# An eight-core block of four gated layers: another order of the front, the ternary passes and the key transposes

## What was changed

It reorders work on all engines of the layers before the experts.

- Front: both halves of the values are turned (`turn_values`) and copied before the scores; `score(1)` waits for both copies. `weight_sums(0)` comes after `gather(0)`. TensorE gets two more filler matmuls at the start, one after `score(0)` and two in `score(2)`, and `weight_sums(1)` moves behind the transposes of `x1`.
- Ternary passes: the second half of `w2` has its magnitudes summed by VectorE (`abs_dve`), not by ScalarE. ScalarE takes `signs` of the second half of `w1` after the copy `xh1`, and the first half of `w3` is rounded and signed in two parts. VectorE computes the variance of `x1` before `w1`-index 1's sum (`inverse(1)`), and the mask after `xl1`.
- `gh_f`: the second half is copied by VectorE. The keys' projection goes to another bank, is copied out by VectorE and squared by GpSimd; ScalarE spreads the values into `vz`.
- Attention: `spread_keys(0)` and `turn_keys(0)` come before the queries, and VectorE makes both parts of `xr2`.
- Before the experts: 6 filler matmuls where there were 8, 1 where there were 2, and `xr3` is copied half by ScalarE, half by VectorE.

The diff, without the semaphore declarations and most context:

```diff
@@ -223,7 +223,7 @@
         OUT_BANK, V0_BANK, V1_BANK = 4, 4, 5
-        T_BANK, SUM_BANK, K_BANK, V_BANK = 5, 6, 0, 3
+        T_BANK, SUM_BANK, K_BANK, V_BANK = 5, 6, 5, 3
         LN2_BANKS, LN3_BANKS = (7, 4), (6, 7)
@@ -368,11 +369,11 @@
-            def units(w, h):
+            def units(w, h, cols):
...
                 pool.wait_ge(s_ffn[w][h], 16)
-                a = wraw[w][:, half_of(w, h)]
+                a = wraw[w][:, cols]
                 nc.gpsimd.tensor_scalar(a, a, inv[:, w:w + 1], ROUND, ALU.mult, ALU.add).then_inc(units_pool, 1)
@@ -386,13 +387,15 @@
             last.then_inc(vz_ones, 1)
-            units(0, 0)
-            units(1, 0)
+            units(0, 0, half_of(0, 0))
             rsqrt(1, 2)
-            pool.wait_ge(conv_done, 1)
+            for c0, c1 in HPARTS:
+                units(1, 0, slice(c0, c1))
             nc.gpsimd.memset(gg_s[:, HE:SDB * P], 0.0).then_inc(pads_set, 1)
             nc.gpsimd.memset(g[:, HID:HB * P], 0.0).then_inc(g_pad, 1)
-            units(2, 1)
+            units(2, 1, half_of(2, 1))
+            pool.wait_ge(k_taken, 1)
+            nc.gpsimd.tensor_tensor(ksq, kraw, kraw, ALU.mult).then_inc(ksq_done, 1)
             rsqrt(3, 3)
@@ -404,6 +407,9 @@
+            act.wait_ge(vT_done, 2)
+            nc.scalar.copy(vbd[:, KB_FIRST:], ps[:, V1_BANK, 0:NB * P - KB_FIRST]).then_inc(v_ready, 1)
             def magnitudes(w, h):
@@ -413,26 +419,24 @@
             nc.scalar.activation(tgate, gates, ACT.Tanh).then_inc(tg_ready, 1)
-            act.wait_ge(vT_done, 2)
-            nc.scalar.copy(vbd[:, KB_FIRST:], ps[:, V1_BANK, 0:NB * P - KB_FIRST]).then_inc(v_ready, 1)
             magnitudes(1, 0)
-            magnitudes(1, 1)
-            def signs(w, h):
-                nc.scalar.activation(tern[w][:, half_of(w, h)], wraw[w][:, half_of(w, h)], ACT.Sign, bias=unround).then_inc(signs_done, 1)
+            def signs(w, cols):
+                nc.scalar.activation(tern[w][:, cols], wraw[w][:, cols], ACT.Sign, bias=unround).then_inc(signs_done, 1)
...
             act.wait_ge(units_pool, 1)
-            signs(0, 0)
-            act.wait_ge(units_dve, 1)
-            signs(0, 1)
+            signs(0, half_of(0, 0))
+            magnitudes(1, 1)
             act.wait_ge(xcT_done, 1)
             nc.scalar.copy(xh1, two(T_BANK)).then_inc(xh1_done, 1)
+            act.wait_ge(units_dve, 1)
+            signs(0, half_of(0, 1))
             magnitudes(2, 0)
-            act.wait_ge(units_pool, 2)
-            signs(1, 0)
-            magnitudes(2, 1)
+            for i, (c0, c1) in enumerate(HPARTS):
+                act.wait_ge(units_pool, 2 + i)
+                signs(1, slice(c0, c1))
             act.wait_ge(rs1_ready, 1)
@@ -440,25 +444,25 @@
             act.wait_ge(units_dve, 2)
-            signs(2, 0)
-            act.wait_ge(kproj_done, 1)
-            nc.scalar.activation(ksq, ps[:, K_BANK, 0:D], ACT.Square).then_inc(ksq_done, 1)
+            signs(2, half_of(2, 0))
             half = HB // 2
-            for i in range(2):
-                act.wait_ge(gT_done, i + 1)
-                nc.scalar.copy(gh_f[:, half * i:half * (i + 1), :],
-                               ps[:, 6 + i, 0:half * P].rearrange("p (j t) -> p j t", j=half)).then_inc(gh_done, 1)
-            act.wait_ge(units_pool, 3)
-            signs(2, 1)
-            nc.scalar.copy(kraw, ps[:, K_BANK, 0:D]).then_inc(k_taken, 1)
+            act.wait_ge(gT_done, 1)
+            nc.scalar.copy(gh_f[:, 0:half, :], ps[:, 6, 0:half * P].rearrange("p (j t) -> p j t", j=half)).then_inc(gh_done, 1)
+            act.wait_ge(units_pool, 4)
+            signs(2, half_of(2, 1))
             nc.scalar.preload_act_table_set("natural_log_exp_and_others")
...
             nc.scalar.activation(nry, nrv, ACT.Exp, scale=-0.5).then_inc(krs_done, 1)
-            act.wait_ge(xcT_done, 2)
-            nc.scalar.copy(xr2[:, 0, :], ps[:, LN2_BANKS[0], 0:P]).then_inc(xr2_act, 1)
+            act.wait_ge(vz_ones, 1)
+            act.wait_ge(vproj_done, 1)
+            v = ps[:, V_BANK, 0:D].rearrange("p (g j d) -> p g j d", j=4, d=AD)
+            for r in range(VS):
+                last = nc.scalar.copy(vz.rearrange("p (g j) c -> p g j c", j=4)[:, r:PIECES_A:VS, :, VW * r:VW * r + AD],
+                                      v[:, r:PIECES_A:VS])
+            last.then_inc(v_taken, 1)
             for c in range(KD):
@@ -472,9 +476,8 @@
             nc.scalar.preload_act_table_set("silu_and_others")
-            for k in range(KD):
-                act.wait_ge(xcT_done, 3 + k)
-                nc.scalar.copy(xr3[:, k, :], ps[:, LN3_BANKS[k], 0:P]).then_inc(xr3_done, 1)
+            act.wait_ge(xcT_done, 3)
+            nc.scalar.copy(xr3[:, 0, :], ps[:, LN3_BANKS[0], 0:P]).then_inc(xr3_act, 1)
             act.wait_ge(rs3_ready, 1)
@@ -610,15 +613,18 @@
             nc.vector.bn_stats(stats[1], x1).then_inc(stats_done, 1)
-            inverse(1)
-            below_mask(1)
             aggregate(1)
             variance(1).then_inc(var_ready, 1)
+            inverse(1)
             dve.wait_ge(xh1_done, 1)
             nc.vector.tensor_tensor(xl1, two(T_BANK), xh1.bitcast(F32), ALU.subtract).then_inc(xl1_done, 1)
+            below_mask(1)
             ternary_high(1)
...
             nc.vector.tensor_scalar(rs1, rstd[1], mean(0), None, ALU.mult).then_inc(rs1_ready, 1)
+            dve.wait_ge(s_ffn[2][1], 16)
+            nc.vector.tensor_reduce(asum[:, 2, 1:2], wraw[2][:, half_of(2, 1)], AX.X, ALU.add,
+                                    apply_absolute_value=True).then_inc(abs_dve, 1)
             nc.vector.tensor_scalar(fs_a, rstd[1], mean(1), tgate[:, 2:3], ALU.mult, ALU.mult).then_inc(fs_ready, 1)
@@ -630,31 +636,24 @@
                 nc.vector.tensor_tensor(g[:, c0:c1], ps[:, 2 * i + 1, 0:c1 - c0], sil[:, c0:c1], ALU.mult).then_inc(g_ready, 1)
-            dve.wait_ge(ksq_done, 1)
-            nc.vector.tensor_reduce(nss, ksq.rearrange("p (h d) -> p h d", d=AD), AX.X, ALU.add).then_inc(kss_done, 1)
+            dve.wait_ge(kproj_done, 1)
+            nc.vector.tensor_copy(kraw, ps[:, K_BANK, 0:D]).then_inc(k_taken, 1)
             half = HB // 2
+            dve.wait_ge(gT_done, 2)
+            nc.vector.tensor_copy(gh_f[:, half:, :], ps[:, 7, 0:half * P].rearrange("p (j t) -> p j t", j=half)).then_inc(gh_dve, 1)
             for i in range(2):
-                dve.wait_ge(gh_done, i + 1)
+                dve.wait_ge((gh_done, gh_dve)[i], 1)
                 nc.vector.tensor_tensor(gl_f[:, half * i:half * (i + 1), :],
...
                                         gh_f[:, half * i:half * (i + 1), :].bitcast(F32), ALU.subtract).then_inc(gl_done, 1)
-            dve.wait_ge(vz_ones, 1)
-            dve.wait_ge(vproj_done, 1)
-            v = ps[:, V_BANK, 0:D].rearrange("p (g j d) -> p g j d", j=4, d=AD)
-            for r in range(VS):
-                last = nc.vector.tensor_copy(vz.rearrange("p (g j) c -> p g j c", j=4)[:, r:PIECES_A:VS, :, VW * r:VW * r + AD],
-                                             v[:, r:PIECES_A:VS])
-            last.then_inc(v_taken, 1)
+            dve.wait_ge(ksq_done, 1)
+            nc.vector.tensor_reduce(nss, ksq.rearrange("p (h d) -> p h d", d=AD), AX.X, ALU.add).then_inc(kss_done, 1)
             dve.wait_ge(s_pack, 16)
...
             center(2, x2)
-            nc.vector.bn_stats(stats[2], x2).then_inc(stats_done, 1)
-            dve.wait_ge(xcT_done, 2)
-            nc.vector.tensor_copy(xr2[:, 1, :], ps[:, LN2_BANKS[1], 0:P]).then_inc(xr2_dve, 1)
             def spread_keys(c):
@@ -668,9 +667,13 @@
             dve.wait_ge(krs_done, 1)
-            dve.wait_ge(k_taken, 1)
             dve.wait_ge(kz_zero, 1)
             spread_keys(0)
+            nc.vector.bn_stats(stats[2], x2).then_inc(stats_done, 1)
+            dve.wait_ge(xcT_done, 2)
+            for k in range(KD):
+                nc.vector.tensor_copy(xr2[:, k, :], ps[:, LN2_BANKS[k], 0:P]).then_inc(xr2_dve, 1)
             aggregate(2)
@@ -712,6 +715,8 @@
             nc.vector.bn_stats(stats[3], x3).then_inc(stats_done, 1)
+            dve.wait_ge(xcT_done, 4)
+            nc.vector.tensor_copy(xr3[:, 1, :], ps[:, LN3_BANKS[1], 0:P]).then_inc(xr3_dve, 1)
             aggregate(3)
@@ -780,13 +785,16 @@
-            def score(i):
+            def score(i, beside=0):
...
                                                 start=True, stop=True, tile_position=(SB * n, 0), skip_group_check=True)
+                c0 = sum(WIDTHS[slice(*BATCHES[i])])
+                for _ in range(beside):
+                    last = nc.tensor.matmul(ps[:, BATCH_BANK[i], c0:BANK], ones, ones[:, 0:BANK - c0], start=True, stop=True)
                 last.then_inc(conv_scored, 1)
@@ -800,7 +808,11 @@
             def weight_sums(w):
-                pe.wait_ge(abs_done, 2 * (w + 1))
+                if w == 2:
+                    pe.wait_ge(abs_done, 5)
+                    pe.wait_ge(abs_dve, 1)
+                else:
```

(79 more changed lines are left out.)

## The computation

```python
x = x + tanh(g_xattn[0]) * conv_mixer(ctx, ctx, layernorm(x), ssm_kernel, D)   # heads of 8, causal convolution over 256 positions
x = x + tanh(g_ffn[0])   * ternary_ffn(layernorm(x), w1, w3, w2)               # hidden 682
x = x + tanh(g_xattn[1]) * attention(layernorm(x), ctx, Wq, Wk, Wv)            # 32 heads of 8, RMS-normed q and k
x = x + tanh(g_ffn[1])   * moe(layernorm(x), gate_w, gate_b, shared, routed)   # 16 experts, top 4, hidden 176

def ternary_quant(w):
    s = mean(abs(w))
    return clip(round(w / s), -1, 1) * s
def ternary_ffn(x, w1, w3, w2):
    return (silu(x @ w1q.T) * (x @ w3q.T)) @ w2q.T
```

## Where the time went without the edit

| | |
|---|---|
| median of 3 runs | 78.48 us (77.58 to 79.09) |
| the profiled execution | 78.34 us |
| its spans | 73.8 to 76.6 us over the cores, core 1 the longest |
| granted TensorE clock, mean of the span | 1.000 on cores 0, 3, 5 and 7; 0.977 or 0.978 on cores 1, 2, 4 and 6 |
| spans of cores 0, 3, 5, 7 | 73.8, 73.9, 74.9, 74.7 us |
| spans of cores 1, 2, 4, 6 | 76.6, 75.8, 75.4, 75.1 us |
| busy on core 1 | PE 89%, ACT 49%, DVE 45%, POOL 12% |

### One profiled run, no edit

How to read it: one execution, slowest core, us unless ns; L and a number is a source line. 1 busy time by engine, 2 the same in 40 slices (tenths; PEclk the granted TensorE clock), 3 DMA queues, 4 the chain that set the end, 5 groups by cost and what they waited for, 6 DMA issues and landing times.

```text
span 76.6 us, 1435 instructions; the slowest of 8 cores (73.8 to 76.6 us)
## 1 busy us (share of the span) xinstructions
PE 68.4 (89%) x549; PEld 53.0 (69%) x549; DVE 34.8 (45%) x102; ACT 37.8 (49%) x79; POOL 9.3 (12%) x27
## 2 busy tenths in 40 slices
PE   4979167999998989799999999999999999999960
PEld 4966065597876969687596656768686767689830
DVE  0160399939677686600781872222250404152020
ACT  6043057389969963699641436251534334336100
POOL 6150430404842000000002000000000000000000
PEclk9999997589999999999999999999999999999999
DMA  0979999999999999999999941000000000000002
GB/s 6 208 124 280 259 300 269 366 318 316 345 353 332 355 327 333 342 329 338 350 295 347 322 168 48 0 0 0 0 9 0 0 0 0 0 0 0 0 0 69
DMA packets 3174, 13.60 MB, mean 178 GB/s; under 512 B 480, under 2 KB 864, under 8 KB 2400
## 3 DMA queue, kind: packets, MB, share of 16 engines
q1 hardware_dynamic: 3168, 13.52, 55.5%
HBM read 13.39 MB, written 0.13 MB: 177 GB/s over the span
## 4 chain that ended last, share of the span: by engine, by line
PE 75%; DMA 9%; DVE 8%; issue 2%; ACT 2%; SPq 1%; DVEq 0%
PE ps L1003 27%; PE ps L1027 14%; DMA lags<-in_lags 9%; PE ps L774 5%; PE ps L797 5%; PE ps L1017 4%; PE ps L847 3%; PE ps L946 3%; PE ps L936 3%; DVE weighed_s L561 2%; PE ps L890 2%; PE ps L913 1%; DVE weighed_s L556 1%; PE ps L899 1%; PE ps L811 1%
## 5 line engine op out<-in xcount | busy, mean ns | idle before, releaser
L1003 PE MATMUL ps<-wpair,xr 128*128 128x352 f32 (+1 forms) x64 | 20.2, 461 | 0.0
L1003 PEld LDWEIGHTS ps<-wpair,xr 128*128 128x128 f32 x64 | 11.6, 190 | 5.4
L774 PE MATMUL ps<-ones 128*128 128x128 f32 x60 | 10.1, 323 | 1.0 <-DVE ones L589 1.0
L1027 PE MATMUL ps<-wpair,gt 128*128 128x256 f32 x44 | 10.8, 379 | 0.0
L774 PEld LDWEIGHTS ps<-ones 128*128 128x128 f32 x60 | 9.2, 234 | 1.0 <-DVE ones L589 1.0
L1027 PEld LDWEIGHTS ps<-wpair,gt 128*128 128x128 f32 x44 | 8.2, 190 | 2.0
L496 ACT ACTIVATE sg<-pr,rs3sq 128x352 f32<-128x352 f32 x8 | 4.7, 589 | 7.7 <-DVE pr L731 7.7
L731 DVE TENSOR_TENSOR pr<-ps,s 128x352 f32<-128x352 f32 x8 | 4.2, 525 | 9.4 <-PE ps L1003 9.4
L741 DVE TENSOR_TENSOR gg<-sg,prob 128x352 f32<-128x352 f32 x8 | 4.2, 525 | 7.0 <-ACT sg L496 6.9
L409 ACT ACTIVATE tern<-wf 128x682 fp32r<-128x682 f32 (+1 forms) x6 | 4.8, 796 | 4.9 <-DMA wf<-in_w 4.9
L506 ACT COPY gt<-ps 128x384 f32<-128x384 f32 (+1 forms) x8 | 3.6, 451 | 5.9 <-PE ps L1017 5.9
(11 more groups left out here) (142 smaller groups left out, 92.2 us busy)
## 6 DMA issues: line engine op xcount, KB each, us to landing
wpair<-in_pairs SPq DMA_DIRECT2D x6, 1088.0 KB, 25.8
wf<-in_w SPq DMA_DIRECT2D x4, 341.0 KB, 9.1
wpair<-in_pairs SPq DMA_DIRECT2D x1, 976.0 KB, 14.6
wpair<-in_pairs SPq DMA_DIRECT2D x1, 960.0 KB, 25.2
wf<-in_w SPq DMA_DIRECT2D x2, 384.0 KB, 11.5
ctxp<-in_wkv SPq DMA_DIRECT2D x1, 640.0 KB, 12.8
wshared<-in_shared SPq DMA_DIRECT2D x1, 608.0 KB, 30.7
lags<-in_lags SPq DMA_DIRECT2D x1, 576.0 KB, 7.1
```

Source lines behind the costliest of these rows:

```text
L774: nc.tensor.matmul(ps[:, bank, 0:cols].rearrange("p (r n) -> p r n", n=P), ones, ones.unsqueeze(1).broadcast_to([P, cols // P, P]), start= ...
L1003: last = nc.tensor.matmul(hbank(c, w)[:, 0:b.shape[1]], a, b, start=n == 0, stop=n == len(terms[w]) - 1)
L1027: last = nc.tensor.matmul(moe_acc, a, b, start=c == 0 and n == 0, stop=c == STEPS - 1 and n == len(terms) - 1, skip_group_check=True)
```

## Timing with the edit

Change in run time: +0.59%.

The changed kernel takes 78.12 us as the median of 20 runs (77.81 to 86.38), the kernel before 78.60 us in its own 20 (77.02 to 80.18). The ratio of after to before is 1.0059 with a 95% interval of 1.0032 to 1.0085: 0.6% slower. The two say different things because the ratio uses fast runs alone, those near the fastest of each kernel. The kernel before spreads over 3 us, while 18 of the changed kernel's 20 runs lie between 77.81 and 78.74 us. Both are within 1% of no change.

What follows compares the result with a forecast made beforehand. One chain through TensorE, VectorE and ScalarE, convolution to first expert, was the bound: minus 0.9 plus 0.9 minus 0.3 us with clock lost, near minus 1.5 where held; over the slowest core minus 0.9, 77.6 us, range 76.3 to 78.8.

Steps and rivals of the forecast that it cites:

- 0.9 us for certain in the front: Front: the second turn of values (0.67 us) and weight_sums (about 0.2) leave core 1's chain, saving 0.9 us.
- the new order alone as a gain of 0.3 us: Whole chain: minus 0.9 plus 0.9 minus 0.3 gives minus 0.3 us with the clock lost as before.
- the way to the other side: score(0) and score(1), behind turns and copies, delay the weighing; a core loses clock, VectorE's queue delays g 1 us: 79.2 us.
- Up to 1.5 us more if the clock holds: Gather's 64 products: 3.67 us at clock near 0.5, 2.17 at 1.0; extra work before them may hold the clock.
- minus 0.3 and minus 1.5: Forecast sums: minus 0.3 us with the clock lost as before, near minus 1.5 us where it holds.
- The ternary stage gives back 0.5 us: Before g: VectorE gets a 768-column reduction, estimated 0.9 us, ahead of inverse(2), units and g: plus 0.5 us.
- The copies of kraw and gh_f add 0.3: VectorE's copies of kraw and half of gh_f, ahead of gl_f, add about 0.3 us.
- xr2 on one engine adds 0.1 to 0.2: Both halves of xr2 made on one engine add 0.1 to 0.2 us.
- Three fillers fewer before the experts save 0.3: x3 centered at 39.40 us, fillers hold TensorE until about 39.77; two fewer there, one fewer behind save 0.3 us.

## Afterwards

### Why the prediction was wrong in its sign, though the time fell into its range

The forecast was 77.6 us, within 76.3 to 78.8, about 1% faster. The medians are 78.60 and 78.12 us, but by the ratio of the runs the change is 0.6% slower (1.0059, interval 1.0032 to 1.0085). The step that failed is "0.9 us for certain in the front": at full clock the front became 0.36 us longer (the first weighing 0.23 us later behind the lags, and 0.13 us more from there to x1). The ternary stage was the second, sized at 0.5 us where it took 0.86. The prediction had the new order alone as a gain of 0.3 us; it is a loss of about 1.3 at full clock. That the time lies in the range is luck: the clock gave back about 1.5 us, of which the forecast had counted on 0.6.

**The main cause.** At full clock the changed order is about 1.3 us slower, and most of that is the ternary stage (0.86 us of 1.42 between equal instructions), where VectorE's queue has less room than its new work: with the old order of that stage alone put back, the changed kernel took 77.00 us (76.92 to 77.53) in place of 78.12, and x1 to g took 6.07 us in place of 7.11. Against it, cores rarely lose TensorE's clock any more, which is worth about 1.5 us on the slowest core. In 18 of 19 runs of the kernel before that were made beside the experiments (all but one of 85.86 us), 45 of 144 cores had a mean granted clock below 0.99 and spans of 76.19 us in the mean, the others 74.37. The slowest core was a lowered one in all 18, with 76.6 us in the mean, while the slowest at full clock took 75.0. In 19 of the 20 runs of the changed kernel (all but one of 86.38 us) 4 of 152 cores were lowered, and the others took 75.86 us; the slowest core took 76.4 us in the mean, the slowest at full clock 76.3. So the order costs the slowest core at full clock 1.3 us, and what a lowered core adds to it fell from 1.6 us to 0.1. In the eight quickest of the 18 runs before, the slowest core took 76.1 us: against those the change is slower, against all 18 a little faster.

**"0.9 us for certain in the front": wrong.** The prediction took the second turn of values (0.67 us) and w1's sum (0.2) off the chain. On a core at low clock the stretch from the first weighing to x1 fell from 8.12 us in the mean to 7.48 (one core after). At full clock it rose from 6.62 to 6.75 us. TensorE's work did leave the chain, but VectorE was as late: 6.0 us of weighing, and then the rounding of w1 (0.88 us), which stands ahead of x1 in its queue. On core 7 of the kernel before, that rounding and TensorE's last product of `gather` had ended within 0.1 us of each other (14.17 and 14.20 us), so there was next to nothing to take from TensorE alone. With the rounding moved behind x1, x1 came 0.32 us sooner, and all of it was lost again before g. The rise comes with the fillers: without the five new ones the stretch took 6.50 us. The prediction read the chain from the slowest core, whose clock had fallen, and priced the other four cores from it. Besides, the first weighing now begins 0.26 us after the lags land, not 0.03, since both turns and the fillers stand ahead of the first scores; the prediction named this only as the way to the other side.

**"Up to 1.5 us more if the clock holds": right in kind.** Cores that lost clock took 1.5 us more for this stretch before (8.12 against 6.62), and the clock holds on nearly all cores now. The sum that the prediction made of it doesn't come out: minus 0.3 and minus 1.5 are minus 1.8 us, not minus 1.5. It is the front that holds it and not the ternary order: in the four other kernels that kept both turns and the five fillers ahead of the weighing, one of them with the ternary stage put back, 3 of 176 cores were lowered, while in the kernel before with w2's reduction moved to VectorE 29 of 80 were. Without the five new fillers the kernel took 79.05 us (78.94 to 79.33), and one core needed 1.94 us for the eight products that turn the values, which take 1.06. How much of the held clock is the fillers' and how much the second turn's isn't settled: 4 of 32 cores were lowered without the fillers, against 31% before and 3% after. The Trainium skill, TensorE: Matmul & The Clock Gate, Part 1, tells of the same two levels, of which an idle array gets the lower. The level agrees: core 2 of the changed kernel had a granted clock of 0.50 from 12 to 14 us, and TensorE had stood idle for 1.00 us before 9.70. But the idle stretch alone doesn't decide it here: with the ternary order put back, core 2 stood idle for 1.09 us at the same place and kept 1.000.

**"The ternary stage gives back 0.5 us": the mechanism right, the size too small.** At full clock it gives back 0.86 us. The reduction was priced well (0.9; it took 0.94), and cutting it to 8 columns gave 0.65 us and 77.40 us. What was missed is the rest of the queue. w3's sum comes behind x1's transposes and w1's signs, so VectorE's mask is no longer done in the idle time ahead of `xl`; and the mask took 0.82 us in place of 0.56, the ternary values 1.06 in place of 0.92. Before, VectorE had 1.29 us of idle time ahead of w2's sum on two cores and 0.62 on six; after, it has 0.31 on all. With the reduction as the only change to the kernel before, two cores paid nothing and six paid 0.55 to 0.56 us, by that same room. What makes the room small on the six is GpSimd's power of the variance: begun 0.15 us behind VectorE's ternary pass it took 1.18 us, begun ahead of it or with it 0.55, and VectorE's next instruction waited 0.45 us for it. Nor can one queue's order be put back alone: with w3's sum early again but GpSimd's order kept, x1 to g fell by only 0.23 us, as GpSimd's rounding of w3 then came late. x1's transposes did come sooner on two of the four full-clock cores (1.69 and 1.62 us after x1, now 0.92), and that is inside the 0.86.

**"The copies of kraw and gh_f add 0.3": right.** From g to the first `gl_f` 1.76 us before and 2.05 in every kernel with the new copies. No run put them back alone, so this is read from traces only.

**"xr2 on one engine adds 0.1 to 0.2": wrong.** x2 to the first turned query takes 4.07 us in both. The new order of keys and queries and both copies on VectorE together change nothing; which of them gives and which takes wasn't measured.

**"Three fillers fewer before the experts save 0.3": wrong in size.** They saved 0.09 us (x3 to the first expert product 1.80, then 1.71). The prediction took 39.77 us, the modelled end of the row of fillers, for the start of the transposes; the timeline has them start at 39.60, and x3's centering ended at 39.40. There were 0.2 us to take, not 0.4. That the new copies of `xr3` took back a part is argued only.

### What to carry to other kernels

Read an order change on a core at full clock and on one that lost it: a chain read from a core with a lowered clock shows TensorE as the bound where, at full clock, another engine's queue ends within 0.1 us of it. Before work is moved onto an engine ahead of a wait, count that engine's idle time there on every core and what stands ahead of the gap: a reduction of 0.94 us was free where the gap was 1.29 us, on two cores, and cost 0.55 us where it was 0.62, on six. When several reorderings come as one change, put back one stage at a time: here the change without its ternary part takes 77.00 us, against 78.12 with it and 78.60 before.

### What the runs showed of the hardware

A VectorE pass over weights in SBUF with one tensor input took longer when GpSimd's pass over weights had begun ahead of it. The mask of 682 columns took 0.56 us when GpSimd's rounding began 0.18 us after it (all cores before), and 0.81 to 0.82 when it began 0.14 us before (the seven full-clock cores after). VectorE's rounding of 682 columns took 0.88 us beside GpSimd's (0.84 us, begun 0.33 us earlier) and 0.57 alone, when it stood behind x1's centering. It goes the other way too: GpSimd's power of one column took 0.55 to 0.56 us in every core of the eight profiled kernels where it began ahead of VectorE's ternary pass, or within 0.01 us of it, and 1.18 to 1.19 in all those where it began 0.15 to 0.16 us behind. The Trainium skill, GPSIMD Engine Reference, "Specifications", has GpSimd's SBUF interfaces shared with VectorE, with contention where VectorE runs in a two-port mode or with two SBUF inputs; these durations agree.

TensorE can be slow with a granted clock of 1.000 in the records: the eight products that turn the values and took 1.94 us in place of 1.06 fell into a stretch (4 to 8 us of core 2, without the five fillers) whose mean granted clock is given as 1.00. The idle time ahead of them, 0.64 us, doesn't explain it: on core 4 of the same run the turns took 1.06 us after 0.89 us of idle time. So the column of the clock alone does not show every slow stretch at the start of a kernel; the durations of equal instructions do.
